# One token tile's k, turned by a DMA transpose before and by TensorE and a ScalarE copy after

### Which function is being tuned?

```python
def _L0_attn_ref(x, w_qkv, w_out):
    qkv = jnp.einsum('bld,ed->ble', x, w_qkv)      # 16 heads of 64
    q, k, v = (_phi(qkv[0]), _phi(qkv[1]), qkv[2])  # _phi = elu + 1
    def step(carry, inp):
        S, z = carry
        S = S + k_t[..., :, None] * v_t[..., None, :]   # state: k times v over tokens
        z = z + k_t
        num = jnp.einsum('bhde,bhd->bhe', S, q_t)
        den = jnp.maximum(jnp.sum(z * q_t, axis=-1, keepdims=True), EPS)
        return ((S, z), num / den)
    ...
    return jnp.einsum('bld,ed->ble', out, w_out)
x = x + _layernorm(_L0_attn_ref(_layernorm(x), w_qkv, w_out))
...
x = x + _layernorm(_L0_ffn_ref(_layernorm(x), ...))   # router scores, top 512, attention, MLP
```

### Which lines change?

The transfer `turn_k` and its semaphores go. A new kind of group, `("k", n+1)`, turns the tile by eight TensorE transposes into one `pj` bank, and ScalarE copies the bank to `ktm`. The group stands in the list of period `n` ahead of the two v groups. TensorE's loop over a period is not edited: it still takes one group of the rest of the list ahead of `turn_o`, and the others behind `spread_scores`. ScalarE's loop is edited so that it evicts the fourth qk group and the k group ahead of its copy `turned_o`, and both v groups behind it. The first tile's k is a group at the end of the start.

```diff
--- before.py
+++ after.py
@@ -34,6 +34,8 @@
 
     blk, j = n // 4 + 1, n % 4
     r = [("qk", blk, 4 * j + i) for i in range(4)] if n >= 4 else []
+    if n + 1 < NT:
+        r += [("k", n + 1)]
     if n < 28:
         r += [("v", n + 4, 0), ("v", n + 4, 1)]
     if 24 <= n < 28:
@@ -87,6 +89,7 @@
     START_QK += [("qk", 1, _i), ("qk", 0, 6 + _i)]
 START_QK += [("qk", 1, g) for g in range(10, 16)]
 START_GROUPS = START_QK + [("v", t, hf) for t in range(4) for hf in range(2)]
+START_GROUPS += [("k", 0)]
 ORDER = list(START_GROUPS)
 for _n in range(NT):
     ORDER += period_groups(_n)
@@ -311,7 +314,6 @@
             sem("s_xln"))
         s_xT = [sem("s_xT0"), sem("s_xT1")]
         s_g, s_eva, s_evv, s_phi = sem("s_g"), sem("s_eva"), sem("s_evv"), sem("s_phi")
-        s_kT = [sem("s_kT0"), sem("s_kT1")]
         s_A, s_Am, s_o, s_S, s_S7, s_Sbd = (sem("s_A"), sem("s_Am"), sem("s_o"),
                                             sem("s_S"), sem("s_S7"), sem("s_Sbd"))
         s_den, s_on, s_oT, s_op = sem("s_den"), sem("s_on"), sem("s_oT"), sem("s_op")
@@ -400,15 +402,6 @@
                     xlnT.ap((blk % 2) * 4096 + (m % 4) * 128, (512, 8), (1, 128)),
                     xln.c((m % 2) * 1024, 1024)).then_inc(s_xT[m % 2], 16)
 
-            def turn_k(n):
-                blk = n // 4
-                e.wait_ge(s_phi, PHI[("qk", blk, 7)] + 1)
-                if n >= 2:
-                    e.wait_ge(s_S, n - 1)
-                e.dma_start_transpose(
-                    ktm.ap((n % 2) * 1024, (128, 8), (1, 128)),
-                    qk.c(qk_at(blk, False, n % 4, 0), 1024)).then_inc(s_kT[n % 2], 16)
-
             def load_res(m):
                 if m >= 2:
                     e.wait_ge(s_x1, m - 1)
@@ -426,13 +419,10 @@
 
             for m in range(11):
                 load_x(m)
-            turn_k(0)
             for dst, src in ((wbc.c(0, 1024), wr_in), (iota.c(0, 512), c_iota),
                              (g1T.c(0, 8), g1_in), (mask.c(0, 128), c_mask)):
                 e.dma_start(out=dst, in_=src[:, :]).then_inc(s_const, 16)
             for n in range(NT):
-                if n + 1 < NT:
-                    turn_k(n + 1)
                 load_res(n)
                 if n + 8 < NT:
                     turn_xln(n + 8)
@@ -699,8 +689,7 @@
                 wait_evicted(e, key)
                 if g == 0 and blk >= 2:
                     e.wait_ge(s_A, 8 * (blk - 1))
-                    for i in range(2):
-                        e.wait_ge(s_kT[i], 32 * (blk - 1))
+                    e.wait_ge(s_g, GI[("k", 4 * (blk - 2) + 3)] + 1)
                 a = (p % 2) * 1024
                 e.scalar_tensor_tensor(
                     qk.ap(qk_at(blk, g >= 8, 0, g % 8), (1024, 4), (1, 128)),
@@ -1205,6 +1194,12 @@
                     e.copy(dst.ap((t % 4) * 1040 + 520 * hf, (65, 8), (1, 64)),
                            src[:, 0:512].rearrange("p (a b) -> p a b", b=64)
                            ).then_inc(s_eva, 1)
+                elif key[0] == "k":
+                    m = key[1]
+                    if m >= 2:
+                        e.wait_ge(s_S, m - 1)
+                    e.copy(ktm.c((m % 2) * 1024, 1024), src.bitcast(BF16)[:, 0:1024]
+                           ).then_inc(s_eva, 1)
                 elif key[0] == "h":
                     b, qt = key[1], key[2]
                     if qt == 0:
@@ -1309,10 +1304,10 @@
                     x1_roots(n - 1)
                 state_copy(n)
                 rest = groups[3 if n >= 4 else 0:]
-                for key in rest[:-1]:
+                for key in rest[:2 if n >= 4 else 1]:
                     evict(key)
                 turned_o(n)
-                for key in rest[-1:]:
+                for key in rest[2 if n >= 4 else 1:]:
                     evict(key)
                 if n + 9 < 36:
                     x_root(n + 9)
@@ -1465,6 +1460,14 @@
                                      buf.c(a + (4 * hf + k) * 128, 128),
                                      identf.c(0, 128), start=True, stop=True,
                                      is_transpose=True)
+                elif kind == "k":
+                    m = key[1]
+                    e.wait_ge(s_phi, PHI[("qk", m // 4, 7)] + 1)
+                    for k in range(8):
+                        r = e.matmul(dst.bitcast(BF16)[:, k * 128:(k + 1) * 128],
+                                     qk.c(qk_at(m // 4, False, m % 4, k), 128),
+                                     identb.c(0, 128), start=True, stop=True,
+                                     is_transpose=True)
                 elif kind == "h":
                     k8 = 4 * key[1] + key[2]
                     e.wait_ge(s_h2, k8 + 1)
@@ -1561,7 +1564,7 @@
 
             def state(n):
                 t, j = n % 16, n % 4
-                e.wait_ge(s_kT[n % 2], 16 * (n // 2 + 1))
+                wait_evicted(e, ("k", n))
                 for pair in range(8):
                     for par in range(2):
                         h = 2 * pair + par
```

### What did one profiled run look like?

One profiled execution on the slowest core, in us unless ns is written; L12 is line 12 of the kernel. 1 busy time (PEld: TensorE's weight loads), 2 busy tenths in 40 slices (PEclk: granted clock), 3 DMA queues, 4 the chain that ended last, 5 costly groups with the idle time before them and its releaser, 6 DMA issues.

```text
span 1342.6 us, 22341 instructions; the slowest of 8 cores (1335.3 to 1342.6 us)
## 1 busy us (share of the span) xinstructions
PE 1045.0 (78%) x6660; PEld 500.7 (37%) x6660; DVE 744.5 (55%) x1816; ACT 570.0 (42%) x1191; POOL 172.9 (13%) x373
## 2 busy tenths in 40 slices
PE   3797778887878879787887875659465769999994
PEld 1343344443433334344444432334132334444442
DVE  3445667776676767677776665555344461033343
ACT  2564444655554455445544332236244353333111
POOL 3000111101011010101213111101010002013010
PEclk9899888998888879888988877759776889999997
DMA  9943444343433524223453713526772244955011
GB/s 228 171 87 72 98 116 88 102 111 79 103 87 76 115 63 112 79 71 103 105 108 87 140 66 55 123 73 117 128 137 62 47 88 76 163 79 152 16 63 47
DMA packets 143653, 130.70 MB, mean 97 GB/s; under 512 B 114566, under 2 KB 115078, under 8 KB 142768
## 3 DMA queue, kind: packets, MB, share of 16 engines
q1 hardware_dynamic: 125136, 78.70, 25.1%
q0 software_dynamic: 17824, 50.33, 19.3%
q10 hardware_dynamic: 576, 0.24, 0.1%
HBM read 114.56 MB, written 20.97 MB: 101 GB/s over the span
## 4 chain that ended last, share of the span: by engine, by line
PE 56%; DVE 20%; issue 11%; DMA 5%; ACT 5%; DVEq 1%; SPq 1%; ACTq 0%; POOLq 0%
PE pj L1447 14%; PE pj L1497 11%; PE pOO L1528 9%; PE pj L1455 8%; DMA arena<-arena 4%; DVE arena L835 3%; DVE arena L773 3%; DVE arena L808 2%; PE pj L1748 2%; PE pj L1481 2%; PE pXY L1513 2%; PE pOO L1748 1%; PE pXY L1748 1%; ACT arena L1183 1%; DVE arena L743 1%
## 5 line engine op out<-in xcount | busy, mean ns | idle before, releaser
L1447 PE MATMUL pj<-arena 128*128 128x512 bf16 x1280 | 296.6, 386 | 4.4 <-DVE arena L900 2.7
L1455 PE MATMUL pj<-arena 128*128 128x512 bf16 x640 | 192.3, 459 | 6.0 <-DVE arena L1042 6.0
L1447 PEld LDWEIGHTS pj<-arena 128*128 128x128 bf16 x1280 | 123.4, 99 | 154.2 <-issue 17.0
L1497 PE MATMUL pj<-arena 128*128 128x512 bf16 (+1 forms) x704 | 162.4, 390 | 8.8 <-DVE arena L1042 5.0
L705 DVE SCALAR_TENSOR_TENSOR arena<-arena 128x512 bf16<-128x512 f32 x128 | 89.7, 701 | 87.0 <-ACT arena L1183 85.4
L1528 PE MATMUL pOO<-arena 128*128 128x512 bf16 x512 | 133.3, 407 | 2.5 <-DVE arena L793 2.0
L716 DVE TENSOR_TENSOR arena<-pXY,arena 128x512 bf16<-128x512 f32 x128 | 82.0, 682 | 66.7 <-PE pXY L1513 66.3
L1455 PEld LDWEIGHTS pj<-arena 128*128 128x128 bf16 x640 | 68.3, 112 | 99.5 <-issue 52.7
L1497 PEld LDWEIGHTS pj<-arena 128*128 128x128 bf16 (+1 forms) x704 | 68.5, 100 | 96.3 <-issue 22.0
L1589 PE MATMUL pOO<-arena 128*128 128x128 f32 x31 | 12.2, 393 | 113.6 <-DVE arena L785 113.6
L502 POOL TENSOR_SCALAR arena<-arena 128x1 f32<-128x1 f32 x32 | 8.0, 251 | 666.1 <-DVE arena L785 666.1
(11 more groups left out here) (190 smaller groups left out, 1554.1 us busy)
## 6 DMA issues: line engine op xcount, KB each, us to landing
arena<-x_in SPq DMA_DIRECT2D x64, 512.0 KB, 4.5
out<-arena SPq DMA_DIRECT2D x32, 512.0 KB, 5.2
arena<-w POOLq DMA_DIRECT2D x23, 256.0 KB, 5.4
arena<-w POOLq DMA_DIRECT2D x10, 512.0 KB, 15.1
arena<-w POOLq DMA_DIRECT2D x5, 1024.0 KB, 21.4
arena<-aqk POOLq DMA_DIRECT2D x16, 256.0 KB, 13.1
arena<-fqk POOLq DMA_DIRECT2D x16, 256.0 KB, 8.0
arena<-av POOLq DMA_DIRECT2D x2, 1024.0 KB, 29.8
```

What stands on the lines that cost most here:

```text
L1447: r = e.matmul(dst[:, 0:512], wa.c(key[2] * 1024 + k * 128, 128), xlnT.c(base + k * 512, 512), start=(k == 0), stop=(k == 7))
L1455: r = e.matmul(dst[:, 0:512], xlnT.c(base + k * 512 + (key[1] % 4) * 128, 128), wa.c(16384 + key[2] * 4096 + k * 512, 512), start=(k == 0) ...
L1497: r = e.matmul(dst[0:m, 0:512], src.c(a + k * m, m), xlnT.c(b * 4096 + k * 512, 512), start=(k == 0), stop=(k == 7))
```

### What were the times without the change?

| what | value |
|---|---|
| time of three runs | 1343.21, 1345.11, 1354.72 us (median 1345.11) |
| the profiled execution's own time | 1344.18 us |
| its span (slowest core) | 1342.6 us |
| TensorE (PE) busy | 1045.0 us, 78% |
| VectorE (DVE) busy | 744.5 us, 55% |
| ScalarE (ACT) busy | 570.0 us, 42% |
| 220 to 860 us: PE, DVE, ACT busy | 509.60, 438.06, 294.53 us of 640 |
| 220 to 860 us: mean granted TensorE clock | 0.88 of full |
| chain that ended last, whole span | PE 56%, DVE 20%, issue 11%, DMA 5%, ACT 5% |

### Faster or slower?

The edit cost 5.6% of the run time.

The changed kernel takes 1424.0 us against 1345.8 us: 78 us more, a ratio of 1.0565 (95% interval 1.0504 to 1.0626). The profiled execution took 1424.02 us, its slowest core 1422.5 us. A fourth execution of the changed kernel, 1501.7 us, was in a slow state, with the cores of one die at a granted clock of 0.76 to 0.77, and is left out of the comparison.

What follows compares the result with a forecast made beforehand. Each period was taken as a loop of TensorE and VectorE, lengthened only by work behind TensorE's wait at the spread: 28 x 1.9 = 53 us, a little less for four periods, so 1345 + 50 = 1395 us, range 1372 to 1420.

Steps and rivals of the forecast that it cites:

- VectorE leads from the attention to the spread: Each period, attention to spread: VectorE's normalising, router and score lead, TensorE waits 3.9 us each; work ahead of that wait is free.
- the eight transposes cost nothing in that stretch: Turning k on TensorE, ahead of the wait at the spread: about 0.61 us, which falls into the wait.
- the transfer's going gives nothing back: The removed transfer was not waited for: it lands in 3.1 us, issued nearly a period ahead.
- 28 moved groups cost 1.9 us each, 53 us in sum: First v group pushed behind the spread in 28 periods: 28 x 1.9 = 53 us, a little less for the first four.
- the first v group behind the wait pays the low clock, and the second runs in about 1.9 us: Behind the spread: the first v group takes over the second's 3.30 us at low clock, the second takes about 1.9 us.
- a case in which both groups pay in full (1435 us): Behind the spread: the longer gap keeps the clock low for both v groups; each period pays 3.3 us, time near 1435.
- ScalarE's copy of k is free because the reader of the copy behind it comes later too: ScalarE's k copy, 1.04 us, delays the copy of the turned output, whose reader also comes later; no cost counted.

### Why the forecast had the cause and missed the size

The forecast was 1395 us, in a range of 1372 to 1420; measured were 1424.0 us against 1345.8 us before. The main cause is the one that was forecast: the k group (the eight new transposes) takes the one place ahead of the turning of the output, and one v group (eight matmuls that project v) per period moves behind the spread of the scores, that is, from time in which TensorE waits for VectorE anyway into TensorE's own part of the loop. With that order alone, k still turned by the transfer, the kernel took 1410.0 us against 1345.4 us for the kernel before on the same chip: 64.6 of the 78 us. With the order put back and the turning left on TensorE and ScalarE it took 1367.8 us.

- That VectorE leads from the attention to the spread, and that work of TensorE is free there: right. Over 30 periods on core 0 that stretch took 272.6 us before, 272.7 us with the change, and 273.4 us when a v group's eight matmuls were run a first time in it, as spare work.
- That the eight transposes cost nothing in that stretch: right. With the transfer back and the transposes kept, but only two columns copied by ScalarE, the time was 1411.8 us, against 1410.0 us for the order with the transfer alone; the two intervals overlap. That the transfer's going gives nothing back rests on the trace alone, in which nothing waits for it; no run took it away by itself.
- That 28 moved groups cost 1.9 us each, 53 us in sum: about right for the work itself, a little high. A v group's row is 1.89 us long, but the next row starts 1.73 us after it (514.89 to 516.62 us before the change). On core 0, 27 groups moved into the periods summed here, and they hold 46.3 us more work, counted at full clock.
- **The step that failed: the first v group behind the wait pays the low clock, and the second runs in about 1.9 us.** That is, the change would cost no low clock beyond what was paid already. It forgot that the moved group had itself kept the wait short. With the change TensorE waits 3.02 us ahead of the spread and 0.64 us shortly before, instead of 2.54 us once, and the low clock lasts into the second group: both groups together took 6.15 us in that period, not 3.3 + 1.9. Over the 30 periods of core 0 the lower clock cost 21.9 us more than before, a term that the forecast put at nothing. With spare matmuls in the wait the two groups took 5.30 us and the kernel 1403.8 us, 20 us less. The forecast did name the clock, but only as a case in which both groups pay in full (1435 us); the truth lay between.
- That ScalarE's copy of k is free because the reader of the copy behind it comes later too: wrong, but small. With the copy cut to two columns the time fell from 1424.0 to 1411.8 us; in the median of the cores 5.7 us of that lie in the periods and 1.1 us ahead of them. The rest lies behind them, where no k is copied, and is not the copy's doing.

The granted clock gives the split. The table sums, for core 0 and 30 periods, the stretch from the spread of the scores to the attention, which TensorE leads. The time lost is the time in which TensorE was busy, times the share of the clock that was not granted; a matmul without a record counts as idle time.

| core 0, us | before | changed | changed, spare matmuls in the wait |
|---|---|---|---|
| spread to attention | 402.0 | 470.0 | 452.7 |
| TensorE idle in it | 23.2 | 23.1 | 23.4 |
| lost to a clock below full | 50.5 | 72.4 | 53.8 |
| the rest, work at full clock | 328.3 | 374.6 | 375.5 |

Of the 68.0 us that the stretch grew by, some 46 us are the move, near what was forecast, and 21.9 us the lower clock; the copy's few microseconds are within them. The spare matmuls leave the needed work as it is and take 18.6 us of the clock's part away. They shorten the wait and add work ahead of it at once; which of the two keeps the clock up was not separated. Core 0 also took 6.9 us more up to the first spread, where period 0's v group moved too, and 8.2 us more behind the first layer, which no theory here explains. Without those 8 us the time would, by estimate, have been near 1416 us, inside the range. So it hangs on two cores that the range was missed (the spans of the other six are 1402.3 to 1414.2 us); that the sum left the clock's part out does not hang on them.

The clock shows in the rows. The window of the changed kernel that holds just the two v groups behind one spread (columns: stretch, its us, busy us and count of PE, PEld, DVE, ACT, POOL, granted clock, DMA share, GB/s):

```profile
562.40:568.70 6.30, 6.29 (x17) 2.33 (x17) 1.18 (x2) 4.11 (x8) 3.03 (x8) 0.57 0.00 1
```

And two of its weight loads, each for one matmul of 512 columns:

```profile
564.36 0.15 PEld L1450 LDWEIGHTS pj<-arena 128*128 128x128 bf16 x1 [0.28 <-issue]
...
564.78 0.15 PEld L1450 LDWEIGHTS pj<-arena 128*128 128x128 bf16 x1 [0.28 <-issue]
```

TensorE is busy for 6.29 of 6.30 us, at 0.57 of full clock: one matmul every 0.42 us, the lower level (1.2 GHz) for most of the stretch. In the three qk groups ahead of this wait, 24 matmuls (one of them without a record) take 554.34 - 549.16 = 5.18 us, 0.216 us each, the upper level (2.4 GHz). The same columns for what stands before, within and behind:

```profile
553.00:560.90 7.90, 5.59 (x70) 3.64 (x69) 6.04 (x18) 3.31 (x8) 0.00 (x0) 1.00 0.51 198
561.00:567.70 6.70, 5.29 (x13) 2.06 (x14) 2.23 (x10) 5.41 (x12) 3.03 (x8) 0.50 0.00 1
567.80:580.00 12.20, 11.99 (x101) 6.13 (x102) 8.09 (x18) 6.07 (x13) 0.00 (x0) 1.00 0.49 115
```

The clock fell at 560.9 us, within the wait of 3.02 us that ends at 562.41 us, and came back before the last of the 16 matmuls had ended. The Trainium skill says in "TensorE: Matmul & The Clock Gate", Part 1, that "the default state is throttled, and activity releases the throttle"; the trace agrees: the clock falls while TensorE waits and is back before the two v groups behind the wait are done.

### What carries over to other kernels?

Where one engine waits for another once per period, look first at what a change moves across that wait: the new k group's own 0.61 us cost nothing, and the 1.9 us group that lost its place cost 65 us in sum over 28 periods. Price a moved matmul at the clock that TensorE will have where it lands, and count that its leaving lengthens the wait behind which the clock is low. And a group that joins a rotation of three PSUM banks changes who waits for whose eviction: with the order put back, the k group left TensorE waiting up to 1.6 us for a bank.

### What was not expected of the hardware?

Spare work made the kernel faster: 28 v groups computed twice, some 48 us more of TensorE, took 20 us off (1424.0 to 1403.8 us).

The slowest core of the changed kernel lost time where no line was changed. From the last spread of the first layer to the end, cores 2 to 7 took 517.8 to 521.5 us, as before the change (520.1 to 524.1 us), but core 0 took 531.7 us and core 1 528.3 us. The windows of core 0 and then of core 2, 915 to 1100 us (columns as above), differ in the granted clock, 0.70 against 0.78:

```profile
915.00:1100.00 185.00, 120.56 (x676) 58.40 (x685) 86.46 (x184) 70.40 (x145) 18.36 (x25) 0.70 0.52 105
```

```profile
915.00:1100.00 185.00, 110.09 (x699) 55.51 (x698) 90.50 (x189) 76.81 (x157) 18.44 (x25) 0.78 0.54 107
```

Within it, from 974 to 1018 us, core 0 had neither of the two levels that the first layer shows:

```profile
974.00:1018.00 44.00, 41.20 (x216) 18.15 (x218) 20.72 (x37) 24.56 (x45) 5.30 (x9) 0.81 0.64 108
```

```profile
974.00:1018.00 44.00, 36.30 (x220) 16.64 (x218) 21.60 (x38) 24.24 (x45) 5.31 (x9) 1.00 0.74 130
```

That is 0.81 on core 0 against 1.00 on core 2. In the profiled executions of all seven kernels this third level shows on cores 0 and 1 of the changed kernel alone, between 934 and 1096 us, and there it comes and goes.

Since the time is that of the slowest core, some 8 us of the 78 come from there. The two other executions that the ratio compares also had one pair of cores at a lower mean clock (0.853 to 0.858, the others 0.865 to 0.873) and longer than the rest. Why a pair gets the lower clock was not tried and stays open; in the profiled execution with the copy cut to two columns no core showed it (521.1 to 525.0 us for all).
